# End tokens of the first row mix corrected by VectorE, and two edge products moved between transposes

## The diff under test

The eight one-column products (two for each end token and feature group, as the trace counts them) and the VectorE steps behind them are gone. ScalarE's middle tap covers all 333 tokens, and VectorE adds `end_shift` to the two end columns of mixT in place, once for each feature group, ahead of the group's two taps. The second and the third edge product of image 1's second block of rows (`conv_rows(1, 0, 1, 1)` and `(1, 0, 1, 2)`), which stood behind the last transposes, stand where the one-column products stood. The declarations of the tiles `end_bias`, `end_tokens` and the semaphore `pe_ends` go too.

```diff
--- before.py
+++ after.py
@@ -624,7 +621,7 @@
             def middle_tap_first(f):
 
                 wait(act, pe_t1, 0, f + 1)
-                act_fn(mixT[:, f, 1:S - 1], A[:, f, 1:S - 1], ACT.Identity,
+                act_fn(mixT[:, f], A[:, f, 0:S], ACT.Identity,
                        scale=mix_scale[:, f, 1:2], bias=mid_bias[:, f:f + 1]).then_inc(first_mid, 1)
 
             def keep_first_residual():
@@ -838,19 +835,12 @@
                 V.scalar_tensor_tensor(res[:, t], h0[:, t], rs1p[:, t:t + 1], row_bout,
                                        ALU.mult, ALU.add).then_inc(res_ok.sem, 1)
 
-            def end_taps_first():
-
-                dve.wait_ge(mid_const, 8)
-                dve.wait_ge(pe_ends, 1)
-                ends = Bk[:, 0, 0:2 * NF].rearrange("p (f e) -> p f e", f=NF)
-                V.tensor_tensor(end_tokens[:], ends, mix_scale[:, :, 1:2].to_broadcast([P, NF, 2]), ALU.mult).then_inc(first_ends, 1)
-                dve.wait_ge(first_ends, 1)
-                V.tensor_tensor(mixT[:, :, 0:S:S - 1], end_tokens[:], end_bias[:], ALU.add).then_inc(first_ends, 1)
-
             def mix_taps_first(f):
 
-                dve.wait_ge(first_ends, 2)
                 dve.wait_ge(first_mid, f + 1)
+                ends = mixT[:, f, 0:S:S - 1]
+                V.tensor_tensor(ends, ends, end_shift[:, f], ALU.add).then_inc(first_ends, 1)
+                dve.wait_ge(first_ends, f + 1)
                 V.scalar_tensor_tensor(mixT[:, f, 1:S], A[:, f, 0:S - 1], mix_scale[:, f, 0:1], mixT[:, f, 1:S],
                                        ALU.mult, ALU.add).then_inc(first_mix, 1)
                 dve.wait_ge(first_mix, f + 1)
@@ -1144,9 +1134,6 @@
             V.tensor_scalar(var1[:, 0], mom1[:, :, 1], EPS, None, ALU.add).then_inc(first_var, 1)
             tile_bias_first(1)
             normalize_first(1)
-            dve.wait_ge(mid_const, 7)
-            V.tensor_tensor(end_bias[:], end_shift[:], mid_bias[:].unsqueeze(2).to_broadcast([P, NF, 2]), ALU.add).then_inc(mid_const, 1)
-            end_taps_first()
             V.tensor_tensor(s_mag[:], s_in, sgn[:], ALU.mult).then_inc(mag_set, 1)
             row_bias_first()
             residual_rows(1)
@@ -1202,13 +1189,6 @@
                     if done:
                         last.then_inc(done.sem, 1)
 
-            def end_token_first(end, rows, t, at):
-
-                for f in range(NF):
-                    last = mm(Bk[:, 0, 2 * f + end:2 * f + end + 1], norm[0:rows, t, f * P:(f + 1) * P],
-                              ident[0:rows, at:at + 1], start=True, stop=True)
-                return last
-
             def transposes(src, ready, n, done):
 
                 for t in range(NT):
@@ -1482,17 +1462,15 @@
             conv_rows(1, 0, 1, 0)
             wait(pe, norm_ok, 0, NT)
             transpose_tile(norm, 2)
-            end_token_first(1, TXT, 2, TXT - 1)
+            conv_rows(1, 0, 1, 1)
             pe.wait_ge(first_norm, 1)
             transpose_tile(norm, 0)
-            end_token_first(0, P, 0, 0).then_inc(pe_ends, 1)
+            conv_rows(1, 0, 1, 2)
             pe.wait_ge(first_norm, 2)
             transpose_tile(norm, 1, pe_t1)
             pe.wait_ge(seam_rows[1], 32)
-            conv_seam(1, 0, 0)
-            for dx in range(1, 3):
-                conv_rows(1, 0, 1, dx)
-            conv_seam(1, 0, 1)
+            for j in range(2):
+                conv_seam(1, 0, j)
             pe.wait_ge(first_abs, 5)
             residual_product(1)
             pe.wait_ge(ld_win, 16)
```

More of the change, by code:

```diff
@@ L117, in early_fusion_kernel @@
         mid_bias = sb("mid_bias", [P, NF])
-        end_bias = sb("end_bias", [P, NF, 2])
-        end_tokens = sb("end_tokens", [P, NF, 2])
         col_bsin = col("bsin_bd")[0:SD]
@@ L247, in early_fusion_kernel @@
         first_mid = sem("first_mid")
-        pe_ends = sem("pe_ends")
         first_ends = sem("first_ends")
```

## What the kernel has to compute

```python
w = jnp.asarray(_GRAY_W, dtype=x.dtype)
gray = jnp.einsum('bchw,c->bhw', x, w)[:, None]
edges = jax.lax.conv_general_dilated(gray, scharr, window_strides=(1, 1), padding='SAME', dimension_numbers=('NCHW', 'OIHW', 'NCHW'))
...
h = (x - mu) * jax.lax.rsqrt(var + eps) * ln_g + ln_b
hc = jnp.transpose(h, (0, 2, 1))
mixed = jax.lax.conv_general_dilated(hc, mix_w, window_strides=(1,), padding=[(1, 1)], dimension_numbers=('NCH', 'OIH', 'NCH'), feature_group_count=hc.shape[1])
mixed = jnp.transpose(mixed + mix_b[None, :, None], (0, 2, 1))
u = jnp.tanh(mixed @ Wi + bi)
x_state = jnp.tanh(mixed @ Wsin + bsin)
decay = jax.nn.sigmoid(mixed @ Wd + bd)
```

## The kernel as it stood

| | before |
|---|---|
| median of 3 runs | 338.88 us (338.60 to 339.08) |
| the profiled execution: its time, its span | 339.14 us, 337.4 us |
| TensorE busy | 332.7 us, 99% |
| VectorE busy | 269.6 us, 80% |
| ScalarE busy | 154.9 us, 46% |
| 15.50 to 17.00 us: TensorE, VectorE, ScalarE busy | 1.23, 1.10, 0.60 us |
| 17.00 to 19.70 us: the same | 2.70, 2.56, 1.78 us |
| 19.70 to 21.50 us: the same | 1.80, 1.76, 1.20 us |
| granted clock in these stretches | 1.00 |

### Profiler output for the unedited kernel

How to read it: one execution, slowest core, us unless ns; L and a number is a source line. 1 busy time by engine, 2 the same in 40 slices (tenths; PEclk the granted TensorE clock), 3 DMA queues, 4 the chain that set the end, 5 groups by cost and what they waited for, 6 DMA issues and landing times.

```text
span 337.4 us, 6023 instructions
## 1 busy us (share of the span) xinstructions
PE 332.7 (99%) x2222; PEld 239.2 (71%) x2222; DVE 269.6 (80%) x596; ACT 154.9 (46%) x272; POOL 29.7 (9%) x49
## 2 busy tenths in 40 slices
PE   8999999999999999999999999999999999999996
PEld 7867676777577866787676866777666875777665
DVE  5798999989997999889997999979998875626122
ACT  4478856067504662258513663067522644034110
POOL 5301200030001100110001100101001100000000
PEclk9999999999999999999999999999999999999999
DMA  6940041003300122001400123001200000001001
GB/s 202 327 134 0 1 127 40 2 1 99 108 2 0 42 77 92 0 1 56 149 0 0 40 62 103 0 0 43 72 2 0 12 31 2 1 0 42 2 0 40
DMA packets 15660, 16.14 MB, mean 48 GB/s; under 512 B 2375, under 2 KB 13859, under 8 KB 15639
## 3 DMA queue, kind: packets, MB, share of 16 engines
q1 hardware_dynamic: 15257, 15.52, 14.6%
q10 hardware_dynamic: 382, 0.34, 0.3%
HBM read 9.96 MB, written 2.73 MB: 38 GB/s over the span
## 4 chain that ended last, share of the span: by engine, by line
PE 85%; issue 10%; DVE 3%; POOL 1%; ACT 0%; POOLq 0%; DVEq 0%
PE psQ L1310 21%; PE psQ L1311 21%; PE psQ L1368 7%; PE psB L1235 5%; PE psA L1235 5%; PE psB L1303 5%; PE psQ L1319 2%; PE psA L1200 2%; PE psQ L1379 2%; PE psQ L1224 2%; PE psB L1242 2%; PE psA L1293 2%; PE psB L1246 1%; PE psQ L1221 1%; PE psB L1310 1%
## 5 line engine op out<-in xcount | busy, mean ns | idle before, releaser
L1310 PE MATMUL psQ<-r0h,w 128*128 128x333 f16 x512 | 145.7, 304 | 0.1
L1311 PE MATMUL psQ<-r0l,w 128*128 128x333 f16 x512 | 145.7, 304 | 0.0
L541 ACT ACTIVATE r<-psQ 128x666 f16<-128x666 f32 x32 | 23.2, 724 | 104.7 <-PE psQ L1311 104.7
L1310 PEld LDWEIGHTS psQ<-r0h,w 128*128 128x128 f16 x512 | 49.5, 97 | 26.3 <-issue 3.7
L741 DVE SCALAR_TENSOR_TENSOR edge<-gray,taps,edge 128x512 f32<-128x512 f32 x96 | 67.1, 746 | 0.2
L1311 PEld LDWEIGHTS psQ<-r0l,w 128*128 128x128 f16 x512 | 49.5, 97 | 23.2
L961 DVE SCALAR_TENSOR_TENSOR r<-psQ,r 128x666 f16<-128x666 f32 x32 | 27.3, 853 | 30.6 <-ACT r L541 30.5
L1368 PE MATMUL psQ<-w,r 128*128 128x256 f16 x224 | 26.7, 272 | 0.0
L443 POOL TENSOR_TENSOR rs<-var,neg_half 128x3 f32<-128x3 f32 x7 | 8.6, 1234 | 186.0 <-DVE var L935 186.0
L1368 PEld LDWEIGHTS psQ<-w,r 128*128 128x128 f16 x224 | 21.6, 98 | 2.9
L541 ACT ACTIVATE r0h<-psQ 128x666 f16<-128x666 f32 x24 | 17.3, 725 | 10.0 <-PE psQ L1311 6.0
(11 more groups left out here) (172 smaller groups left out, 491.1 us busy)
## 6 DMA issues: line engine op xcount, KB each, us to landing
img<-in_x_dram SPq DMA_DIRECT2D x7, 768.0 KB, 5.0
gray<-gray SPq DMA_DIRECT2D x12, 225.8 KB
out_dram<-outb SPq DMA_DIRECT2D x7, 256.0 KB
k_raw<-in_L_ffn_k_dram SPq DMA_DIRECT2D x1, 1024.0 KB, 6.5
w_in<-in_w_pack_dram SPq DMA_DIRECT2D x1, 704.0 KB, 8.0
h<-in_txt_dram SPq DMA_DIRECT2D x8, 77.0 KB
out_dram<-outb SPq DMA_DIRECT2D x7, 77.0 KB
img<-in_x_dram SPq DMA_DIRECT2D x4, 128.0 KB, 3.0
```

Of the source, the lines that this page charges most:

```text
L541: act_fn(dst[:, 2 * q:2 * q + 2, 0:S], src[:, :, 0:S], ACT.Relu).then_inc(done.sem, 1)
L1310: mm(dst, lhs, high[:, k, 0:S], start=first, stop=False)
L1311: return mm(dst, lhs, low[:, k, 0:S], start=False, stop=last)
```

## On the chip

Run time stayed within half a per cent, up by 0.16%.

The changed kernel takes 339.36 us (median of 20 runs, 338.96 to 340.05), the kernel before 338.89 us (20 runs, 338.36 to 339.38). The ratio is 1.0016, 95% interval 1.0009 to 1.0022: 0.47 us slower, by the interval 0.3 to 0.75 us.

A forecast was written before the change was run, and what follows sets the result against it. TensorE is full, but VectorE's last tap was to release the state projection: the 0.86 us saved counts for nothing, the corrections add 0.1 to 0.2 us, so 338.88 + 0.15 = 339.0 us, range 338.5 to 339.5.

The forecast's parts named there:

- TensorE's 0.86 us is not the last wait any more: Up to the state projection's second half at 20.69 us, TensorE's work shrinks by 0.86 us, but VectorE's last tap decides.
- the corrections stand in the tap chain, plus 0.1 to 0.2 us on the state projection: VectorE's two corrections, 0.20 us each, delay its last tap from 19.82 to 20.17 us; TensorE takes it at 20.78.
- the rest of the first batch follows, the shift should pass through: Behind the state projection TensorE stays 99% busy to the end, so the 0.15 us delay reaches the total time.
- The other side: A hidden wait frees TensorE earlier or the state chain keeps 0.86 us: half 338.4, all 338.0 us; over 0.2% faster 0.08.

## Looking back

### Why the prediction was right in the mixer and short in the sum

**The outcome and its main cause.** The kernel became 0.47 us slower (0.3 to 0.75 by the interval). By the traces about two thirds of that, 0.33 us, come from a place 50 us behind the change: at 73.05 us VectorE pauses between two aggregation steps of a layer norm, and the second starts 0.39 us behind the first instead of about 0.08. It waits for no engine there; the gap stands at a fixed count of VectorE's instructions, and the change took four away. The rest, 0.17 us, comes from the mixer of image 0, where the corrections of the end tokens stand in the tap chain. Putting four instructions back as waits for something long done, near 1 us, where VectorE is idle, removed the gap and brought the kernel to 338.89 us, the time of before; the same four waits placed behind 76 us left the gap, at 339.43 us. Taking four instructions from the kernel before, with the mixer as it was, made the same gap, and with it the stage from image 0's decay gate to image 1's feed-forward was 55.30 us long instead of 54.97. In all four kernels with the gap that stage was 55.29 to 55.31 us, in all four without it 54.96 or 54.97. (The whole times would give the gap more: 0.54 us between the kernels with the waits behind and ahead. The split of 0.33 and 0.17 rests on the traces, whose sum is 0.50 us; a mixer's share of 0.17 us lies inside the intervals of the kernels whose gap was removed, -0.24 to +0.37 us with four waits and -0.17 to +0.41 us with twelve, and these don't show it by themselves.)

**Why the gap costs there.** At 73 us VectorE's chain (aggregation, variance, and the output step `outb`) ends in the emptying of the buffer that TensorE needs next; TensorE's weight loads waited 0.4 and 0.3 us for it after, and 0.2 us before. In the kernel before the same count falls between two of the three statistics steps ahead of the aggregation. They take 1.07 us together before and after, so nothing shows there; that their length of about 0.33 us each hides the gap is argued, not shown.

**What the gap probably is.** The queue named "instruction" moved a piece 0.6 to 0.7 us behind the end of the gap at 73 us in all four kernels that have it (at 73.9 us after the change), and in the four without it at 67.1 to 67.9 us. Its 8 pieces are 0.07 MB. So the gap looks like VectorE's stream passing into its next piece. That this is the mechanism is argued from the count and from these transfers, and not everything fits. That the transfer came at 67.9 us in the kernel before, 4 us ahead of where the count puts the gap, is not explained. In the kernel before with four instructions fewer a second gap stood 128 instructions ahead of the one at 73 us, until 18.17 us, and the next piece came only at 20.1 to 20.2 us, where the kernel before has one too, without a gap.

The Trainium skill, "Runtime: NRT & Kernel Launch", section on instruction fetch mechanics, says that an engine's instructions are refilled by DMA in blocks of 16 KiB, which is 256 instructions, and that crossing a block's boundary costs little that isn't hidden. The traces agree in part: transfers of a queue named "instruction" are there, but the two visible gaps in one kernel were 128 instructions apart, and where the gap was not hidden it cost 0.33 us of the kernel's time. If these gaps are crossings, VectorE's block is no longer than 128 instructions here.

**The step "TensorE's 0.86 us is not the last wait any more" was right.** The forecast said that the two edge products moved ahead of the last transposes give nothing, because the next product waits for VectorE's last tap. With the two products put back behind the transposes, the mixer stage (from VectorE's last normalization step to the decay gate) was as long as with them moved (5.11 and 5.10 us), and TensorE's weight load waited the same 0.35 us for the last tap.

**The step "the corrections stand in the tap chain, plus 0.1 to 0.2 us on the state projection" was right in the mixer.** The mixer stage grew from 4.93 to 5.10 us, by 0.17 us. The forecast put the last tap 3.19 us behind the last transposes (20.17 - 16.98) and the product that takes it 3.80 (20.78 - 16.98); they were at 3.16 and 3.80. With the corrections left out (and waits in their place, so that the gap stays hidden) the stage was 0.28 us shorter, and the kernel took 338.72 us.

**The step that failed was "the rest of the first batch follows, the shift should pass through".** The mixer's 0.17 us did pass through, by the traces: without the gap, everything behind the decay gate kept its length. But the sum took everything behind the mixer as unchanged because its work is unchanged, 338.88 + 0.15 = 339.0 us. The term that was missing is the place of VectorE's gap in its own stream, 0.33 us, twice the term that was counted. The time of 339.36 us lies in the range given, 338.5 to 339.5, in its upper part, and the change of 0.16% is within the 0.2% that was thought likely, though its interval reaches 0.22%. That it lies there is in part luck: the range was wide enough for a term that the argument didn't have.

**The other side.** The forecast's way to a faster kernel was that some of the 0.86 us would be kept. In the mixer stage nothing of it was while the corrections stood in the chain; without them the stage was 4.83 us, 0.10 us shorter than before the change.

### What to carry to other kernels

Work taken from a full engine gives nothing while another engine ends the wait behind it: here 0.86 us of TensorE gave nothing, and two corrections of 0.2 us each in VectorE's chain made the stage 0.17 us longer. For differences of a tenth of a per cent, compare the stages that the change doesn't touch as well: a few instructions more or fewer can shift a gap in the engine's stream to a place where it isn't hidden, and that alone was worth 0.33 us. Before a small edit is judged, try it with a few idle waits ahead, so that the engine's instruction count is the one of before.

### What the hardware showed that I had not expected

- VectorE has a gap of about 0.32 us (0.39 us from start to start instead of 0.08) that stands at a count of its instructions. It was seen at 73 us in three kernels (and in the changed one), always between the same two steps where the count was the same, and vanished with 4 or 12 instructions more ahead.
- In the kernel before with four instructions fewer, a second gap stood 128 instructions ahead of it, near 17.6 us, and was longer (0.53 us idle, 0.42 us of the stage). That was in a stretch where the transfers of weights and images still run; whether they made it longer wasn't tried.
- The instruction transfers of queue q14 (8 pieces, 0.07 MB) are about half the size of those of q8 (13 pieces, 0.21 MB).
